# Scores of a pair of heads as two row tiles of 64 rows, and one maximum operation per image

### What is the reference?

```python
def _expert(x, Wqkv, bqkv, Wo, bo, g1, be1, W1, bf1, W2, bf2, g2, be2):
    b, s, d = x.shape
    qkv = x @ Wqkv.T + bqkv
    q, k, v = jnp.split(qkv, 3, axis=-1)
    to_heads = lambda t: t.reshape(b, s, H, HEAD_DIM).transpose(0, 2, 1, 3)
    q, k, v = (to_heads(q), to_heads(k), to_heads(v))
    scale = 1.0 / np.sqrt(HEAD_DIM).astype(np.float32)
    attn = jax.nn.softmax(jnp.einsum('bhqd,bhkd->bhqk', q * scale, k), axis=-1)
    ctx = jnp.einsum('bhqk,bhkd->bhqd', attn, v).transpose(0, 2, 1, 3).reshape(b, s, d)
    ctx = ctx @ Wo.T + bo
    x = _layernorm(x + ctx, g1, be1)
    h = jax.nn.gelu(x @ W1.T + bf1, approximate=False)
    h = jax.nn.gelu(h @ W2.T + bf2, approximate=False)
    return _layernorm(x + h, g2, be2)
```

### What was edited?

Each head of a pair gets its own 64 rows: a row for the barred classes, 48 rows of terms, zeros, and the row of the shift. The products of the two heads use the row tiles at rows 0 and 64 and write into the two banks. The first pass has 8 products as before, of 63 rows; the second has 8 of 64 rows and 70 columns in place of 4 of 128 rows and 140 columns. One maximum operation reads both banks of an image, and TensorE waits for it before the next image's first pass. Loads of keys and of the shift become two each; the query array is half as large.

```diff
-BAR = 2 * TERM
-SHIFT = 127
-KS = SHIFT + 1
+HALF = 64
+SHIFT = HALF - 1
+KS = 2 * HALF
...
-        qs = sb("qs", [KS, 2, H, UC], F16)
+        qs = sb("qs", [KS, 2, H // 2, UC], F16)
...
-                    sp.dma_start(ks[0:BAR, par, :, :], kd[par].rearrange("g a t d n -> (a t d) g n")).then_inc(s_stack[par], 16)
+                    for a in range(2):
+                        sp.dma_start(ks[a * HALF + 1:a * HALF + 1 + TERM, par, :, :], kd[par, :, a].rearrange("g t d n -> (t d) g n"))\
+                            .then_inc(s_stack[par], 16)
...
-                    sp.dma_start(qs[SHIFT:SHIFT + 1, par, :, hf * HC:(hf + 1) * HC],
-                                 shiftd[par, hf].rearrange("(h b) t -> h (b t)", h=H)[None]).then_inc(s_shift[hf], 16)
+                    for a in range(2):
+                        sp.dma_start(qs[a * HALF + SHIFT:a * HALF + SHIFT + 1, par, :, hf * HC:(hf + 1) * HC],
+                                     shiftd[par, hf].rearrange("(g a b) t -> a g (b t)", a=2, b=UB // 2)[a:a + 1]).then_inc(s_shift[hf], 16)
...
             def maxima(c, e, b):
...
-                for hf in range(2):
-                    if b:
-                        pe.wait_ge(half_max_ready, c.by(128) + e * 16 + 2 * b + hf - 1)
-                    for i in range(4):
-                        h = 4 * hf + i
-                        last = mm(pS[0:NT, hf, i * NT:(i + 1) * NT], qs[0:SHIFT, e % 2, h, tokens(b)], ks[0:SHIFT, e % 2, h // 2, tokens(b)],
-                                  start=True, stop=True)
-                    last.then_inc(half_scores_done, 1)
+                else:
+                    pe.wait_ge(max_ready, c.by(64) + e * 8 + b)
+                for p in range(H // 2):
+                    for a in range(2):
+                        s = a * HALF
+                        last = mm(pS[0:NT, a, p * NT:(p + 1) * NT], qs[s:s + SHIFT, e % 2, p, tokens(b)], ks[s:s + SHIFT, e % 2, p, tokens(b)],
+                                  start=True, stop=True, tile_position=(s, 0))
+                last.then_inc(scores_done, 1)
...
             def shifted_scores(c, e, b):
...
                 for p in range(H // 2):
-                    o = pS[0:NT, p // 2, (p % 2) * 2 * NT:(p % 2 + 1) * 2 * NT].rearrange("p (h t) -> p h t", h=2)
-                    last = mm(o, ks[0:KS, e % 2, p, tokens(b)], qs[0:KS, e % 2, 2 * p:2 * p + 2, tokens(b)], start=True, stop=True)
+                    for a in range(2):
+                        s = a * HALF
+                        last = mm(pS[0:NT, a, p * NT:(p + 1) * NT], ks[s:s + HALF, e % 2, p, tokens(b)], qs[s:s + HALF, e % 2, p, tokens(b)],
+                                  start=True, stop=True, tile_position=(s, 0))
                 last.then_inc(shifted_done, 1)
...
-            def half_maxima(c, e, b):
-                for hf in range(2):
-                    dve.wait_ge(half_scores_done, c.by(128) + e * 16 + 2 * b + hf + 1)
-                    V.tensor_reduce(mx[:, b // 4, 4 * hf:4 * hf + 4, b % 4], pS[0:NT, hf, 0:HC].rearrange("p (h t) -> p h t", h=4), AX, ALU.max)\
-                        .then_inc(half_max_ready, 1)
+            def maxima(c, e, b):
+                dve.wait_ge(scores_done, c.by(64) + e * 8 + b + 1)
+                V.tensor_reduce(mx[:, b // 4, :, b % 4].rearrange("p (g a) -> p a g", a=2), pS[0:NT, :, 0:HC].rearrange("p a (g t) -> p a g t", g=4), AX, ALU.max)\
+                    .then_inc(max_ready, 1)
```

More of the change, by code:

```diff
@@ L150, in build @@
         xr = sb("xr", [128, UC])
-        bars = sb("bars", [BAR + 1, UB, NCLS], F16)
+        bars = sb("bars", [128, UB, NCLS], F16)
         qh16 = sb("qh16", [128, 2, UC], F16)
         kh16 = sb("kh16", [128, 2, UC], F16)
-        qs = sb("qs", [KS, 2, H, UC], F16)
+        qs = sb("qs", [KS, 2, H // 2, UC], F16)
         ks = sb("ks", [KS, 2, H // 2, UC], F16)
@@ L241, in build @@
         s_stack = [sem(f"s_stack{i}") for i in range(2)]
-        half_scores_done, half_max_ready, maxima_t_done, shift_ready = (sem(n) for n in (
-            "half_scores_done", "half_max_ready", "maxima_t_done", "shift_ready"))
+        scores_done, max_ready, maxima_t_done, shift_ready = (sem(n) for n in (
+            "scores_done", "max_ready", "maxima_t_done", "shift_ready"))
         s_shiftd = sem("s_shiftd")
@@ L388, in stack @@
                     sp.wait_ge(s_kd, written)
-                    sp.dma_start(ks[0:BAR, par, :, :], kd[par].rearrange("g a t d n -> (a t d) g n")).then_inc(s_stack[par], 16)
+                    for a in range(2):
+                        sp.dma_start(ks[a * HALF + 1:a * HALF + 1 + TERM, par, :, :], kd[par, :, a].rearrange("g t d n -> (t d) g n"))\
+                            .then_inc(s_stack[par], 16)
                     sp.wait_ge(s_qd, written)
                     for a in range(2):
-                        sp.dma_start(qs[a * TERM:(a + 1) * TERM, par, a:H:2, :], qd[par, :, a].rearrange("g t d n -> (t d) g n"))\
+                        sp.dma_start(qs[a * HALF + 1:a * HALF + 1 + TERM, par, :, :], qd[par, :, a].rearrange("g t d n -> (t d) g n"))\
                             .then_inc(s_stack[par], 16)
@@ L540, in maxima @@
                 if b == 0:
-                    pe.wait_ge(s_stack[e % 2], c.by(192) + (e // 2 + 1) * 48)
+                    pe.wait_ge(s_stack[e % 2], c.by(256) + (e // 2 + 1) * 64)
                     if e % E < 2:
@@ L544, in maxima @@
                     at_least(pe, weights_ready, c.by(64) + e * 8)
-                for hf in range(2):
-                    if b:
-                        pe.wait_ge(half_max_ready, c.by(128) + e * 16 + 2 * b + hf - 1)
-                    for i in range(4):
-                        h = 4 * hf + i
-                        last = mm(pS[0:NT, hf, i * NT:(i + 1) * NT], qs[0:SHIFT, e % 2, h, tokens(b)], ks[0:SHIFT, e % 2, h // 2, tokens(b)],
-                                  start=True, stop=True)
-                    last.then_inc(half_scores_done, 1)
+                else:
[6 more added lines that the diff above has]
+                last.then_inc(scores_done, 1)
             def maxima_by_row(c, e, hf):
-                pe.wait_ge(half_max_ready, c.by(128) + e * 16 + 8 * (hf + 1))
+                pe.wait_ge(max_ready, c.by(64) + e * 8 + 4 * (hf + 1))
                 if hf:
@@ L564, in shifted_scores @@
                 if b == 0:
-                    pe.wait_ge(half_max_ready, c.by(128) + e * 16 + 16)
+                    pe.wait_ge(max_ready, c.by(64) + e * 8 + 8)
                 else:
@@ L568, in shifted_scores @@
                 if b % 4 == 0:
-                    pe.wait_ge(s_shift[b // 4], c.by(128) + (e + 1) * 16)
+                    pe.wait_ge(s_shift[b // 4], c.by(256) + (e + 1) * 32)
                 for p in range(H // 2):
-                    o = pS[0:NT, p // 2, (p % 2) * 2 * NT:(p % 2 + 1) * 2 * NT].rearrange("p (h t) -> p h t", h=2)
-                    last = mm(o, ks[0:KS, e % 2, p, tokens(b)], qs[0:KS, e % 2, 2 * p:2 * p + 2, tokens(b)], start=True, stop=True)
+                    for a in range(2):
+                        s = a * HALF
+                        last = mm(pS[0:NT, a, p * NT:(p + 1) * NT], ks[s:s + HALF, e % 2, p, tokens(b)], qs[s:s + HALF, e % 2, p, tokens(b)],
+                                  start=True, stop=True, tile_position=(s, 0))
                 last.then_inc(shifted_done, 1)
@@ L583, in weigh_values @@
                     s, at = 32 * (h % 4), h // 4 * NT
-                    w = pt[:, b % 2, h * NT:(h + 1) * NT]
+                    i = h % 2 * (H // 2) + h // 2
+                    w = pt[:, b % 2, i * NT:(i + 1) * NT]
                     last = mm(pC[s:s + 32, at:at + NT], vtok[e % 2][:, b * H + h, :], w, start=True, stop=True, tile_position=(0, s))
@@ L739, in landmarks @@
                             mm(pL[0:NT, b:b + 1], onehot[:, b, 0:NT], ones16[:, 0:1], start=True, stop=True)
-                        last = mm(pL[BAR:BAR + 32, 64:64 + UB * NCLS], ones16[:, 0:32], onehot[:, :, T0:NT], start=True, stop=True,
-                                  tile_position=(0, BAR))
+                        last = mm(pL[:, 64:64 + UB * NCLS], ones16[:, :], onehot[:, :, T0:NT], start=True, stop=True)
                         last.then_inc(class_counts_done, 1)
@@ L1346, in _ @@
             V.memset(gall[:, :, 0:6], 4.0).then_inc(s_dve, 1)
-            V.memset(qs[0:BAR, :, :, :], 0.0).then_inc(s_dve, 1)
-            V.memset(qs[BAR:KS, :, :, :], ROWK).then_inc(s_dve, 1)
+            V.memset(qs[:, :, :, :], 0.0).then_inc(s_dve, 1)
+            for a in range(2):
+                V.memset(ks[a * HALF:a * HALF + 32, :, :, :], 0.0).then_inc(s_dve, 1)
+                V.memset(ks[a * HALF + 32:a * HALF + HALF, :, :, :], ROWK).then_inc(s_dve, 1)
             V.memset(pt[64:128, :, :], 0.0).then_inc(s_dve, 1)
             V.memset(probs_t[64:128, :], 0.0).then_inc(s_dve, 1)
-            V.memset(ks[BAR:KS, :, :, :], ROWK).then_inc(s_dve, 1)
```

(25 more changed lines are left out.)

### Where does the old version spend its time?

The page is one execution under the profiler, slowest core; times in us unless marked ns, Lnnn a source line. Parts: engine busy times, 40 slices in busy tenths (PEclk is TensorE's granted clock), DMA queues, the critical chain, the costliest instruction groups (busy, mean ns, idle before and its releaser), DMA issues.

```text
span 2547.2 us, 62125 instructions
## 1 busy us (share of the span) xinstructions
PE 2241.9 (88%) x23744; PEld 1697.7 (67%) x23744; DVE 1528.5 (60%) x4075; ACT 1438.9 (56%) x2457; POOL 378.5 (15%) x332
## 2 busy tenths in 40 slices
PE   2757899999999899999999899999999999989986
PEld 2635666776667676777667766776667666666664
DVE  4143577556765577566775577656775567666552
ACT  0031476556665566556665566655675467666664
POOL 0020022011210122001220122101220112110101
PEclk9857999999999999999999999999999999999997
DMA  3302533445434533445345444444445334344441
GB/s 99 96 1 69 144 116 115 127 126 147 122 120 140 146 106 117 135 132 153 107 124 149 126 117 123 137 136 137 118 124 144 102 108 128 115 125 138 146 133 53
DMA packets 196043, 305.50 MB, mean 120 GB/s; under 512 B 19992, under 2 KB 139864, under 8 KB 195400
## 3 DMA queue, kind: packets, MB, share of 16 engines
q1 hardware_dynamic: 195768, 301.64, 40.4%
HBM read 202.78 MB, written 98.79 MB: 118 GB/s over the span
## 4 chain that ended last, share of the span: by engine, by line
PE 66%; ACT 12%; DVE 11%; issue 6%; DMA 2%; SPq 1%; DVEq 0%; POOL 0%; ACTq 0%; POOLq 0%
PE pB L631 10%; PE pA L627 8%; PE pA L500 7%; PE pB L500 7%; PE pS L550 7%; PE pL L647 6%; PE pC L585 4%; ACT pt L1026 4%; PE pA L505 3%; PE pS L572 3%; PE pL L673 3%; ACT r L1026 2%; DVE mx L1393 1%; DVE lms L1464 1%; ACT lms L1026 1%
## 5 line engine op out<-in xcount | busy, mean ns | idle before, releaser
L1393 DVE TENSOR_REDUCE mx<-pS 70x4 f32<-70x280 f32 x1024 | 410.1, 440 | 170.0 <-PE pS L550 166.4
L1026 ACT ACTIVATE g<-pA,bf1c 128x280 f32<-128x280 f32 x512 | 246.2, 493 | 417.9 <-PE pA L627 417.1
L1026 ACT ACTIVATE pt<-pS,lncount 70x560 f32<-70x560 f32 x512 | 369.3, 721 | 179.7 <-PE pS L572 176.9
L631 PE MATMUL pB<-g,effn 128*128 128x280 f32 x1024 | 352.1, 435 | 5.4 <-ACT g L1026 3.2
L1405 DVE COPY cxd<-pC 128x140 f32<-128x140 f32 x512 | 154.0, 301 | 285.7 <-PE pC L585 281.8
L627 PE MATMUL pA<-y,effn 128*128 128x280 f32 x1024 | 319.7, 404 | 1.4 <-DVE y L1425 1.1
L550 PEld LDWEIGHTS pS<-ks,qs 127*70 127x70 f16 x4096 | 211.1, 115 | 126.1 <-DVE mx L1393 53.9
L550 PE MATMUL pS<-ks,qs 127*70 127x70 f16 x4096 | 255.4, 202 | 44.5 <-DVE mx L1393 31.0
L572 PE MATMUL pS<-qs,ks 128*70 128x140 f16 x2048 | 214.2, 226 | 41.1 <-ACT pt L1026 37.9
L572 PEld LDWEIGHTS pS<-qs,ks 128*70 128x70 f16 x2048 | 160.9, 112 | 125.7 <-ACT pt L1026 62.9
L585 PE MATMUL pC<-pt,vtok 128*32 128x70 f32 x8192 | 231.9, 231 | 6.0 <-issue 2.0
(11 more groups left out here) (196 smaller groups left out, 3789.5 us busy)
## 6 DMA issues: line engine op xcount, KB each, us to landing
patches<-x_in SPq DMA_DIRECT2D x48, 784.0 KB, 6.9
sumsd<-cxd SPq DMA_DIRECT2D x64, 560.0 KB, 3.0
effn<-effn_in SPq DMA_DIRECT2D x64, 514.0 KB, 3.7
kd<-kh SPq DMA_DIRECT2D x192, 140.0 KB
qd<-qh SPq DMA_DIRECT2D x192, 140.0 KB
ks<-kd SPq DMA_DIRECT2D x64, 420.0 KB, 4.3
qs<-qd SPq DMA_DIRECT2D x128, 210.0 KB, 3.4
cx<-sumsd SPq DMA_DIRECT2D x64, 280.0 KB
```

Source lines behind the costliest of these rows:

```text
L631: last = mm(pB[:, hf, 0:HC], ef(f, "w2", k * D, (k + 1) * D), halves(g[:, k, :])[:, hf], start=(k == 0), stop=(k == FCH - 1), skip_group_c ...
L1026: return nc.scalar.activation(out_, in_, f, **kw)
L1393: V.tensor_reduce(mx[:, b // 4, 4 * hf:4 * hf + 4, b % 4], pS[0:NT, hf, 0:HC].rearrange("p (h t) -> p h t", h=4), AX, ALU.max)\
```

### How fast was the old version?

| what | value |
|---|---|
| time, median of 3 runs | 2546.75 us (2542.88 to 2546.98) |
| profiled execution: time, span | 2549.05 us, 2547.2 us |
| mean granted TensorE clock | 0.967 |
| TensorE busy (matmul, weight load) | 2241.9 us (88%), 1697.7 us (67%) |
| VectorE, ScalarE, GpSimd busy | 1528.5 us (60%), 1438.9 us (56%), 378.5 us (15%) |
| first pass, line 550: 4096 products of 127 rows and 70 columns | 255.4 us, 202 ns each |
| second pass, line 572: 2048 products of 128 rows and 140 columns | 214.2 us, 226 ns each |
| exponential of the scores, 512 | 369.3 us, 721 ns each |
| VectorE's copy of 140 columns, line 1405, 512 | 154.0 us, 301 ns each |
| idle of VectorE before the maxima | 170.0 us, of which 166.4 us ended by line 550 |
| waits of the first pass on VectorE's maxima | 53.9 us (weight loads), 31.0 us (matmuls) |

### What happened to the run time?

The edit cost 2.3% of the run time.

The changed kernel takes 2605.84 us (median of 4 runs, 2602.6 to 2606.25) against 2546.86 us before: a ratio of 1.0232, 95% interval 1.0214 to 1.0249. The change makes the kernel 59 us slower; 2525 us was forecast. The profiled execution took 2606.25 us with a span of 2604.4 us.

What follows compares the result with a forecast made beforehand. TensorE, 88% busy, was taken to bound the kernel where the change acts. 10 us lost, 10 and 15 won, plus a share for free mode changes, gave 2525 us against 2546.86 before, range 2460 to 2575.

Steps and rivals of the forecast that it cites:

- TensorE loses the early release by the first half but also a hop: Maxima of an image: one of 0.72 us replaces two of 0.79 us chained; some 10 us gained where VectorE is late.
- The first pass takes 0.32 us against 0.30, no gain: First pass on TensorE: eight row tiles with entering and leaving the tiled mode need 0.32 us against 0.30 an image.
- The second pass takes 0.28 us in place of 0.34: Second pass on TensorE: eight 70-column row tiles save 0.06 us an image, 30 us in all, about half reaching the end.
- The share for free changes of mode: Both passes: a chance that row-mode changes cost nothing, giving up to 0.15 us twice an image, near 80 us after overlap.
- The strongest way to the other side: Row tiles don't overlap, mode changes drain the array: first pass 0.45 us instead of 0.30, time 2600 us; slower overall 0.28.
- The loads, more and smaller, lie off the path: DMA: more, smaller loads were claimed to be off the path; no size was given.

### Why was the prediction wrong?

The change made the kernel slower, 2605.84 us against 2546.86 us, where 2525 us was forecast. The main cause is the single maximum with its single wait: TensorE now starts no product of the next image before one operation has read both banks. Put alone into the kernel before, it cost 26 us (2572.8 us, ratio 1.0111, interval 1.0094 to 1.0128); keeping the two maxima and only making TensorE wait for both cost 18 us (2563.62 us, ratio 1.0093, 1.006 to 1.0125). Whether the single operation costs more than its wait is not shown, since these intervals overlap. The other parts are smaller: the row tiles in place of whole-array products 10 us (2605.84 against 2595.76 us), 8.8 us of setup, read from the trace and not run alone, and the loads in two 8.5 us (2555.2 us). That makes 53 of the 59 us, if the parts simply add, which no run tested. The other 6 us were not run alone; eight second-pass products of 70 columns in place of four of 140 are their likeliest cause, since on the whole array such a group fills 0.36 us in place of 0.34, an estimated 10 us over 512 images at most.

- *TensorE loses the early release by the first half but also a hop, which gains some 10 us over about 150 images.* This step failed, with the sign. The maximum was sized rightly (0.72 us forecast, 737 ns measured), but the comparison was made on VectorE alone. Where VectorE is late, four products of the next image used to run beside the second half of the maxima. With one maximum all eight run after it: in the bodies with the first attention it took 1.08 us from the start of the maximum to TensorE's next large product, in place of 1.01. TensorE's matmul wait on the maxima rose from 31 us in 79 waits to 81 us in 120 with the single maximum alone. Part of that replaces a wait that lay between the two halves, but the engine now sits idle in longer pieces (0.71 us where it was 0.42). Of the 23 us between the profiled executions of these two kernels 8 us lie in bodies at full clock, and the missing share of the clock grew by 8 us.

- *The first pass takes 0.32 us against 0.30, no gain: 0.14 us for eight row tiles at 17 ns each, 0.11 for leaving and 0.07 for entering the tiled mode.* Right in the outcome: taking the row tiles out of the first pass alone left the time at 2605.12 us. The terms came out near: the pairs start some 35 ns apart, 18 ns a product; the eight fill 0.25 us with leaving the mode; entry costs 0.10 us, and the float32 group behind is 0.03 us longer. That the pace fits is partly luck, since it was taken from float32 products on column tiles. Where TensorE sets the pace, an image went from 1.29 to 1.40 us; in the bodies with the first attention the row tiles gave that back, 0.2 to 0.4 us a body.

- *The second pass takes 0.28 us in place of 0.34, and half of the 30 us reaches the end.* Failed, at the entry: the 0.28 us can't hold it, for the same eight products with entry and leaving had been put at 0.32 us in the first pass. The group does shrink, from 0.34 to 0.25 us with leaving, but 0.09 us of entry comes ahead of it, since the kernel before came in without a change of mode: from the float32 group ahead to the products behind it is 1.31 us in place of 1.30. Only where TensorE had waited for the exponential just before did a gain stay (0.25 us in place of 0.36). It was lost to the clock. A kernel with row tiles in this pass only was as slow as the changed one (2605.12 us), where the whole array in both passes took 2595.76 us; at full clock its bodies were shorter, 6.5 us over 44 of them, but the missing share of the clock was 54 us in place of 35. Why the clock falls more often there stays open. The intervals of the two kernels, 1.0214 to 1.0248 and 1.0172 to 1.0215, just touch, so these 10 us are less certain than the 26.

- *The share for free changes of mode.* It fell away: entering the row tiles from whole-array products costs 0.09 to 0.10 us here, and leaving them 0.09. The Trainium skill, TensorEngine Tiling (Array Packing), section Tiling Modes, says that changing the mode, unlike changing the tile, drains the engine, without a price; the trace agrees that it costs time, with 0.96 against 1.05 us from the float32 group to the second pass.

- *The strongest way to the other side: row tiles do not overlap and each change of mode drains the array, 2600 us.* The time was nearly met, but half of the mechanism was wrong, so that this is luck. Changes of mode do cost time; but row tiles do overlap: with both heads on one tile the eight products filled 0.39 us in place of 0.25, and the kernel took 2716.59 us. The Trainium skill, TensorE: Matmul & The Clock Gate, Part 3: Packing small matmuls, says that weight loads overlap with products in flight only when their rows differ, though it also lets a weight load go ahead into a background weight buffer. Taken strictly the trace does not bear out the first: on one tile as on the whole array, products with new weights start 34 ns apart, while each weight load takes 105 to 116 ns.

- *The loads, more and smaller, lie off the path.* Failed. One more issue for the keys and one for the shift add 1.03 us on the one queue ahead of the queries' load, of which about half falls into time that the queue waited anyway; alone they cost 8.5 us (ratio 1.0043, 1.0026 to 1.0059). Where these 8.5 us lie is not shown: the profiled execution was only 2 us longer than that of the kernel before.

- *Not looked at.* The setup: new fills of the query and key arrays on VectorE delay the copy that TensorE's first long work waits for from 52.5 to 61.2 us, and that is not caught up: at the first body's copy of the values the changed kernel is 12 us later than the kernel before, and 9 us with whole-array products; the kernels without this setup are not later there. And the clock: the missing share, summed over the run from 250 us on, grew from 25 to 51 us. These 26 us are not a cause beside the others: they lie within the terms above. The single maximum alone grew the share to 34 us; the kernel with the change but whole-array products had 35 us, so 16 us came with the row tiles, more than the 10 us that these cost in all.

### What carries over to other kernels?

When two operations on two buffers become one, look at what the engine ahead did between their two releases: if it filled the first buffer while the second was read, the longer operation saves its fixed cost and takes that overlap away. A tiled group among whole-array products has to pay its entry and its leaving from its own length: here 0.09 to 0.10 us for each met a group of 0.27 to 0.34 us. Before calling extra loads or fills free, find the load that lands latest on the same queue, and the first instruction that the setup holds back. When the distances at full clock say gain and the time says loss, compare the granted clock.

### What did the runs show of the hardware that was not expected?

- Eight float16 products of 70 columns start 31 to 36 ns apart on the whole array and fill 0.27 us ahead of another whole-array group. On two row tiles in turn the two of a pair start 3 ns apart and the pairs 30 to 52 ns, and they fill 0.25 us; on one row tile of 64 rows they start 34 to 55 ns apart and fill 0.39 us. The group behind row tiles starts 127 ns after their last product, in place of 34 ns.
- A wait of 0.77 us was followed by full clock in the kernel before (1.21 us for four float32 products) and by half clock in the changed kernel (1.99 us) and in the kernel where only the wait for the maxima differed (1.66 us, then 2.07 us for the next four); the wait alone does not decide it.
- A fill of one row of 4480 float16 values took VectorE 3.79 us, as long as a fill of 32 such rows.
